# Attention with memory beside a sine and cosine layer: the entrance reordered, the gate row spread by products, and products that compute nothing

## What was changed

The betas are loaded as one row on one partition, ahead of the weights. Their sigmoid is formed on that row by ScalarE, split by VectorE into three bf16 parts, and three products with a row of ones (`gate_spread`) put it on all partitions. Both halves of Wk are asked for ahead of x of segment 1. The first layer norm runs by stages: statistics of both halves of the rows, then the normalisation of both, then the transposes of both. The casts, the gates and the new `keep_busy` (products of the identity with a tile of zeros, whose result nothing reads; `Zn` records 2n of them) move into the lists of steps -1 and 0; the second half of Wq is cast by ScalarE instead of VectorE, and the second half of Wk by VectorE instead of ScalarE. In `shift_rows` a branch that no step of this kernel takes is removed.

```diff
@@ the tiles
-    m_sb = sbt("m_sb", [128, 256], BF16)
+    still = sbt("still", [128, 512], BF16)
@@ the loads
     load_x(0)
-    for n in range(3):
+    T["betas"] = sp.dma(lambda e: e.dma_start(lns[0:1, 0:512], bet_d[0:1, :]), d_c[1])
+    for n in range(4):
         load_w(n)
-    T["betas"] = sp.dma(lambda e: e.dma_start(lns[:, 0:512], bet_d[0:1, :].broadcast_to([128, 512])), d_c[1])
-    load_w(3)
     load_x(1)
     for n in (4, 5):
         load_w(n)
...
+    T["still"] = pool.put(lambda e: e.memset(still[:, :], 0.0), sig=True)
...
     def gates():
-        act.after(T["betas"])
-        a = act.put(lambda e: e.activation(lns[:, 0:512], lns[:, 0:512], AF.Exp, scale=-1.0), sig=True)
+        row, parts = lns[0:1, 512:1024], rr[0][0:1, :]
+        hi, mid, low = parts[:, 0:512], parts[:, 512:1024], rr[1][0:1, 0:512]
+        act.after(T["betas"], T["pool0"])
+        a = act.put(lambda e: e.activation(row, lns[0:1, 0:512], AF.Exp, scale=-1.0), sig=True)
+        act.after(a)
+        a = act.put(lambda e: e.activation(row, row, AF.Ln, bias=gt[0:1, 0:1]), sig=True)
+        act.after(a)
+        a = act.put(lambda e: e.activation(row, row, AF.Exp, scale=-1.0), sig=True)
         dve.after(a)
-        b = dve.put(lambda e: e.tensor_scalar_add(lns[:, 0:512], lns[:, 0:512], 1.0), sig=True)
-        dve.after(b)
-        c = dve.put(lambda e: e.reciprocal(lns[:, 512:1024], lns[:, 0:512]), sig=True)
-        dve.after(c, T["pool0"])
-        dve.put(lambda e: e.tensor_scalar(omg[:, :], lns[:, 512:1024], -1.0, 1.0, ALU.mult, ALU.add))
-        g4 = lns[:, 512:1024].rearrange("p (j r c) -> p j r c", r=2, c=64)
+        a = dve.put(lambda e: e.tensor_copy(hi, row), sig=True)
+        dve.after(a)
+        a = dve.put(lambda e: e.tensor_tensor(row, row, hi, ALU.subtract), sig=True)
+        dve.after(a)
+        a = dve.put(lambda e: e.tensor_copy(mid, row), sig=True)
+        dve.after(a)
+        a = T["gparts"] = dve.put(lambda e: e.tensor_tensor(low, row, mid, ALU.subtract), sig=True)
+
+    def gate_spread():
+        hi, mid, low = rr[0][0:1, 0:512], rr[0][0:1, 512:1024], rr[1][0:1, 0:512]
+        pe.after(T["gparts"], T["pool0"], m0free[0])
+        for n, part in enumerate((hi, mid, low)):
+            t = pe.put(lambda e, part=part, n=n: e.matmul(M0[:, 0:512], ones_r[:, :], part,
+                                                          start=(n == 0), stop=(n == 2)), sig=(n == 2))
+        T["gspread"] = t
+        dve.after(t)
+        dve.put(lambda e: e.tensor_scalar(omg[:, :], M0[:, 0:512], -1.0, 1.0, ALU.mult, ALU.add))
+        g4 = M0[:, 0:512].rearrange("p (j r c) -> p j r c", r=2, c=64)
...
+    def keep_busy(n):
+        k = dunit()
+        pe.after(T["ident"], T["still"], dfree[k])
+        for i in range(2 * n):
+            t = pe.put(lambda e: e.matmul(Dp[k][:, 0:512], ident[:, :], still[:, :], start=True, stop=True),
+                       sig=(i == 2 * n - 1))
+        dfree[k] = t
...
+            if name[0] == "Z":
+                keep_busy(int(name[1:]))
+                continue
+            if name[0] == "G":
+                (gates, gate_spread)[int(name[1])]()
+                continue
...
-    enter = "q0 q1 q2 q3 st0 st1 lnsc k0 k1 k2 k3 lnsh af0 af1 cp ldx"
-    first = """s0 t0- t1- elk- q0 n- q1 W4a s1 elq- st0 q2 q3 W5d L0 s2 st1 k0 k1 s3 sh lnsc k2 k3 a0 sr v0- v1- a1
+    enter = "Z2 W0a W1a G0 q0 q1 q2 q3 Z4 W2a W3d G1 Z3 k0 k1 st0 st1 k2 k3 lnsc lnsh af0 af1 cp ldx"
+    first = """s0 t0- Z3 t1- Z2 elk- q0 n- q1 W4a s1 elq- st0 q2 q3 W5d L0 s2 st1 k0 k1 s3 sh lnsc k2 k3 a0 sr v0- v1- a1
...
+    keep_busy(10)
     for u in range(2):
         ln_stats(0, u)
         ln_scale(0, (u,))
+    for u in range(2):
         ln_shift(0, (u,))
         ln_affine(0, u)
+    for u in range(2):
         transp(0, u)
-    wcast(0, act)
-    wcast(1, dve)
-    gates()
-    wcast(2, act)
-    wcast(3, act)
     load_x(2)
     step(-1, enter)
```

More of the change, by code:

```diff
@@ L165, in build_nc @@
     d_k = [slot("d_k0"), slot("d_k1")]
-    d_m = slot("d_m")
     d_c = [slot(f"d_c{i}") for i in range(4)]
@@ L255, in gates @@
         gt3 = gt[:, :].rearrange("p (j c) -> p j c", c=65)
         dve.put(lambda e: e.tensor_copy(gt3[0:64, :, 0:64], g4[0:64, :, 0, :]))
-        T["g"] = dve.put(lambda e: e.tensor_copy(gt3[64:128, :, 0:64], g4[64:128, :, 1, :]), sig=True)
+        T["g"] = m0free[0] = dve.put(lambda e: e.tensor_copy(gt3[64:128, :, 0:64], g4[64:128, :, 1, :]), sig=True)
         pe.after(T["zin"], T["pool0"])
@@ L518, in shift_rows @@
         rows = qA[64:80, :].rearrange("p (h c) -> p h c", h=8)
[L519 to L527, removed]
+        act.after(t, T.get(("ST", a - 1)))
+        T["m", a] = m1free[0] = act.put(lambda e: e.activation(
+            rows, M1[64:80, 0:256].unsqueeze(1).broadcast_to([16, 8, 256]), AF.Identity), sig=True)
     rz3 = rz[:, :].rearrange("p (r j) -> p r j", r=2)
```

## The program it belongs to

```
xn   = layernorm(x)                      # x: 8 x 4096 x 1024, float32
q, k, v = xn @ Wq, xn @ Wk, xn @ Wv      # 8 heads of 64; segments of 256 rows
gate = sigmoid(betas)                    # 512 values, one per head and column of v
for each of 16 segments, with mem (64 x 64 per head, from 0) and z (from 1/64):
    sq  = elu(q) + 1;  att_mem = (sq @ mem) / (sq @ z)
    sk  = elu(k) + 1;  mem += sk.T @ v;  z += sum(sk)
    att = softmax(q @ k.T / 8) @ v
    out = gate * att_mem + (1 - gate) * att
y = x + out @ Wo + sqrt((xn @ cos(theta + theta_noise))**2 + (xn @ sin(phi + phi_noise))**2)
```

## The kernel as it stood

| | before |
|---|---|
| median of 3 runs, us | 594.26 (594.2 to 594.52) |
| the profiled execution: its own time / its span, us | 596.22 / 594.2 |
| spans of the 8 cores, us | 589.8 to 594.2 |
| mean granted TensorE clock, share of full speed | 0.965 to 0.974 |
| busy share TensorE / VectorE / ScalarE / GpSimd | 90% / 63% / 60% / 3% |
| chain that ended last: TensorE / ScalarE / VectorE / issue / DMA | 83% / 5% / 4% / 3% / 3% |

### Its profile

The page is one execution under the profiler, slowest core; times in us unless marked ns, Lnnn a source line. Parts: engine busy times, 40 slices in busy tenths (PEclk is TensorE's granted clock), DMA queues, the critical chain, the costliest instruction groups (busy, mean ns, idle before and its releaser), DMA issues.

```text
span 594.2 us, 10933 instructions; the slowest of 8 cores (589.8 to 594.2 us)
## 1 busy us (share of the span) xinstructions
PE 535.5 (90%) x3947; PEld 297.0 (50%) x4007; DVE 374.7 (63%) x606; ACT 354.5 (60%) x492; POOL 20.2 (3%) x31
## 2 busy tenths in 40 slices
PE   0578696997999999999999999999999999999994
PEld 0455454644546464555546464646464645544441
DVE  3546484656567767576757676776867674655632
ACT  1425476697856567475747475757565674647534
POOL 1012230100000000000000000000000000000000
PEclk9968988898999999999999999999999999999998
DMA  7999999973275667766677667677677575545341
GB/s 192 286 334 269 283 272 228 251 183 135 72 174 146 132 205 143 213 124 216 115 187 151 162 175 146 200 132 222 109 215 131 135 142 142 108 138 129 133 150 71
DMA packets 131237, 103.30 MB, mean 174 GB/s; under 512 B 108001, under 2 KB 111074, under 8 KB 131186
## 3 DMA queue, kind: packets, MB, share of 16 engines
q1 hardware_dynamic: 126306, 84.79, 56.4%
q0 software_dynamic: 4880, 17.83, 12.3%
HBM read 59.08 MB, written 16.78 MB: 128 GB/s over the span
## 4 chain that ended last, share of the span: by engine, by line
PE 83%; ACT 5%; DVE 4%; issue 3%; DMA 3%; SPq 1%; DVEq 0%; ACTq 0%
PE pd L656 35%; PE pd L362 19%; PE pd L636 9%; PE pd L451 9%; PE pm L477 4%; DMA cos_b<-wk 3%; PE pm L591 3%; ACT PT L578 1%; PE pm L540 1%; DVE nm L484 1%; PE pm L572 1%; PE pmem L558 1%; DVE t L599 1%; DVE st L312 1%; ACT Pn L492 0%
## 5 line engine op out<-in xcount | busy, mean ns | idle before, releaser
L656 PE MATMUL pd<-sin_b,xnT 128*128 128x512 bf16 x486 | 116.5, 379 | 1.5 <-ACT lns L670 0.2
L656 PE MATMUL pd<-cos_b,xnT 128*128 128x512 bf16 x495 | 115.6, 379 | 2.1 <-issue 1.8
L484 DVE TENSOR_REDUCE nm<-pm 128x4 f32<-128x1024 f32 x64 | 78.3, 1223 | 60.3 <-PE pm L477 60.2
L492 ACT ACTIVATE Pn<-pm,nm 128x256 bf16<-128x256 f32 x208 | 81.3, 477 | 24.4 <-DVE nm L484 24.1
L656 PEld LDWEIGHTS pd<-cos_b,xnT 128*128 128x128 bf16 x512 | 47.7, 98 | 55.4 <-issue 0.9
L656 PEld LDWEIGHTS pd<-sin_b,xnT 128*128 128x128 bf16 x512 | 47.1, 98 | 53.6 <-issue 3.0
L362 PE MATMUL pd<-xnT,wq_b 128*128 128x256 bf16 x512 | 68.2, 295 | 2.7 <-DVE wq_b L216 1.8
L362 PE MATMUL pd<-xnT,wk_b 128*128 128x256 bf16 x512 | 63.6, 285 | 3.3 <-ACT wk_b L214 3.3
L663 ACT ACTIVATE rr<-pd 128x1024 bf16<-128x1024 f32 x32 | 32.7, 1020 | 54.8 <-PE pd L656 54.8
L636 PE MATMUL pd<-wo_b,aT 128*128 128x512 bf16 x243 | 62.1, 380 | 0.8 <-ACT v L457 0.2
L362 PEld LDWEIGHTS pd<-xnT,wq_b 128*128 128x128 bf16 x512 | 52.3, 106 | 16.3 <-issue 7.4
(11 more groups left out here) (96 smaller groups left out, 502.7 us busy)
## 6 DMA issues: line engine op xcount, KB each, us to landing
x_sb<-x SPq DMA_DIRECT2D x32, 512.0 KB, 9.0
xr_sb<-x SPq DMA_DIRECT2D x16, 1024.0 KB, 6.8
y<-xr_sb SPq DMA_DIRECT2D x32, 512.0 KB, 3.0
xr_sb<-wq SPq DMA_DIRECT2D x2, 1024.0 KB, 12.1
cos_b<-wk SPq DMA_DIRECT2D x2, 1024.0 KB, 17.6
sin_b<-wv SPq DMA_DIRECT2D x2, 1024.0 KB, 18.5
stg<-th POOLq DMA_DIRECT2D x2, 1024.0 KB, 11.7
stg<-thn POOLq DMA_DIRECT2D x2, 1024.0 KB, 14.0
```

The lines of the kernel that those rows point to most:

```text
L484: T["nm", a] = m0free[0] = dve.put(lambda e: e.reduce_max(nm[:, o:o + 4], M0[:, :].rearrange("p (g c) -> p g c", c=256), axis=AX.X, negate ...
L492: t = act.put(lambda e, h=h, g=2 * bank + sl: e.activation(Pn[u][:, 256 * h:256 * h + 256], M0[:, 256 * g:256 * g + 256], AF.Exp, bias=nm[ ...
L656: t = pe.put(lambda e, kt=kt: e.matmul(Dp[k][:, 512 * half:512 * half + 512], xt[:, 256 * kt + 128 * u:256 * kt + 128 * u + 128], w_b[:, 1 ...
```

## Timing with the edit

Run time stayed within half a per cent, up by 0.24%.

The changed kernel takes 596.12 us (median of 16 runs, 594.31 to 597.22) against 594.32 of the kernel before beside it; the ratio is 1.0024, with a 95% interval of 1.0014 to 1.0034. It is slower by a quarter of a per cent, where a gain of over one per cent was forecast. (Times and ratios here leave out the executions in which one die ran at a lower clock and the time was some per cent longer.) The profiled execution took 596.08 us, with a span of 594.3 us on the slowest core, now core 5.

What follows compares the result with a forecast made beforehand. The entrance was taken as bound first by transfers (the wait for Wk), then by a half-speed TensorE. 4.7 us from an earlier end of K and some 2 from the held clock, together 6.7 us, gave 587.5 us, range 584.3 to 591.5.

Steps and rivals of the forecast that it cites:

- 4.7 us off: Entrance, up to the end of segment 0's K products: with Wk landing earlier they end at 30.4 instead of 35.1 us.
- the staged layer norm lies in pauses and counts as nothing: Entrance: the layer norm by stages, like the gates' row work and spread by products, lies in pauses; counted as nothing.
- Wk lands at 26.4 us and bounds the K products: Kernel before, first segment: Wk's second half lands at 26.4 us, its cast takes 1.9, K products run 28.6 to 35.1.
- the cast of Wk behind Q's evictions is the new limit: ScalarE, first segment: Q ends at 22.5 us, two evictions to 24.6, Wk's cast to 26.5, then K products to 30.4.
- the added products hold the clock up: TensorE, entrance: products that only keep it busy hold the clock; K takes 3.8 us, next Q products bring some 2 more.
- the first Q products, which I had put at 3.8 us: Segment 0's 32 Q products: 6.2 us before, 3.8 at the full clock, from near 18.7 to 22.5 us.
- the 2 us forecast: Segment 1's Q products: they start at half speed, 1.87 us for 8; the held clock saves some 2 us more.
- The way to the other side: Entrance: clock drops, Q ends near 25 us, cast near 29, K starts later, added products delay the rest: about 596; slower 0.08.

## Looking back

### Why the prediction was wrong

The prediction was 587.5 us, with 584.3 to 591.5 as its range, and a chance of 0.86 for faster; measured were 596.12 us, 0.24% slower. Two steps of it failed. It put at nothing what lies between the K products of the first segment and the Q products of the next, and that stretch grew by 2.6 us; this is what made the kernel slower. And it took 4.7 us off ahead of that stretch, a saving that one core promised and the mean of the eight did not show.

**The main cause.** The change moved two small ScalarE operations of segment 1's layer norm (0.30 and 0.20 us) behind the two evictions of K in ScalarE's queue, by moving one name in a list. Their input was ready while ScalarE was idle, and they ran 2.4 us later than they could have (34.61 instead of 32.18 us on core 5). All of segment 1 hangs on them. From the end of K to the next Q products the cores took 6.2 us before and 8.8 after (means of eight cores). With that one name put back and all else as changed, the stretch was 5.5 us and the kernel took 590.3 us, ratio 0.9931 (0.9914 to 0.9948) to before. With the two operations delayed by two further copies the stretch was 11.5 us and the kernel took 597.9 us. In the kernel before, the same move alone lengthened the stretch from 6.2 to 8.3 us and made it slower by 0.17% (0.06 to 0.27), though only on the slowest core: in the mean of the cores the spans stayed equal (589.5 and 589.6 us). So the longer stretch is shown in both kernels, and its full price in the changed one.

That the run with the name put back lies in the predicted range is in part luck. Its next Q products begin at 37.1 us, as in the kernel before (37.2): nothing of the 4.7 us is there. Its gain arises behind, 1.7 us by the first memory update of segment 0 and some 2.3 us more by the first products with the cosine weights.

**That the staged layer norm lies in pauses and counts as nothing.** This is the step that made a loss of the change. I read the staging of the first layer norm in the diff, and not that `lnsc`, the name that records the two operations of the second, had gone from ahead of the K products to behind them. The rows that showed it as a wait (the operation running at 31.9 us, ahead of K's eviction at 35.2, on core 0 of before) were in the timeline.

**That Wk lands at 26.4 us and bounds the K products, which run at half speed to 35.1 us.** This is the largest error in size. It was true of the slowest core, whose page I read. On three more cores K waited for Wk until 28.6 or 28.7 us; the other four started it at 24.5 to 25.4 us, with its cast behind a wait for the transfer of 0.2 to 0.7 us. K ran slowly on that core and one other, in 6.56 and 5.12 us; on six it took 3.65 or 3.66. After the change the cast of Wk's second half starts at 21.7 to 23.8 us. That is 3.2 to 4.8 us earlier on the four late cores, and from 0.5 us earlier to 1.3 us later on the others. The end of K forecast for the changed kernel, 30.4 us, was near the 31.1 measured as a mean; but the 35.1 from which it was taken was one core's, and the mean before was 31.0. So I had taken 4.7 us off, and the mean moved by +0.2; the latest end of K on any core moved from 35.1 to 32.7. The runs that share either entrance up to there agree: the mean end of K was 29.9 us with the two operations moved in the kernel before, and 31.6 and 31.0 with them put ahead or still later in the changed one.

**That the cast of Wk behind Q's evictions is the new limit, and K starts at 26.5 us.** This was right in mechanism. K started at 25.5 to 29.0 us, mean 27.5, behind two evictions and the cast of 1.91 us. With the two operations put ahead, and besides the cast put ahead of the evictions and the added products there left out, K started at 24.4 us and the kernel took 589.7 us, 0.6 us below the run with the two operations alone put ahead; the two intervals overlap, so what the earlier K is worth isn't shown.

**That the added products hold the clock up.** This was right for K, at 3.65 us on all cores, and for the next Q products, where 8 took 1.04 us instead of 1.86 to 1.87. In the longer pause between the two the clock fell all the same, on all eight cores, and rose again ahead of the next Q. It was wrong for the first Q products, which I had put at 3.8 us: they took 5.0 on average. On five cores TensorE waits 2.9 to 3.8 us for Wq's cast just ahead of them, and the granted clock falls to 0.5 between 0.3 us ahead of the end of that wait and 1.2 us behind it. The Trainium skill, "TensorE: Matmul & The Clock Gate", section "HAM oscillation — how this bites in real kernels", says that a wait between groups of matmuls can leave the next group at the low clock; on these five cores the trace agrees (core 4: after 3.77 us of waiting, 5.32 us for 32 products, the clock at 0.5 from 18.8 to 22.2 us). On core 5 the clock had fallen already at 13.7 us, ahead of its wait of 2.10 us, and 32 products took 6.34 us. On the two cores that waited least, 0.9 and 1.2 us, it had risen again ahead of them, and they took 3.65 us. Without any added products the kernel took 599.2 us, 3.1 us more than with them: they were the one part whose worth was larger than I had thought.

**The sum as measured**, in means of eight cores: the end of K +0.2 us instead of -4.7, the stretch behind it +2.6 instead of nothing, so the next Q begins 2.7 us later (37.2 to 39.9); the held clock gives 1.7 us of it back by the first memory update (57.1 to 58.2), near the 2 us forecast.

**The way to the other side that the prediction named**, 596 us by a clock that doesn't stay up, came close in time, half by accident. Its first steps came true on the slowest core, core 5: Q ended near 25 us (24.8), the cast behind its evictions near 29 (28.7), and K started half a microsecond later than on the slowest core of before. But K then ran at the full clock and ended 2.4 us earlier, and what delayed the rest were the two small operations and not the added products, without which the stretch still took 8.25 us.

**What stays open.** Putting the two operations ahead gave 5.8 us, of which the delay itself explains 2.8 (the next Q at 37.1 instead of 39.9, means of the cores). In the profiled executions a further 1.8 us arises between the first memory update and the first products with the cosine weights, where both programs are the same, and goes with the granted clock: from 90 to 120 us it is 0.85 in the mean of the cores of the changed kernel and 0.95 with the two operations ahead, and over the whole span, in all executions counted, 0.969 (16 of them) and 0.976 (4). Why the clock falls there less often in one kernel than in another wasn't settled. It doesn't simply follow the place of the two operations: moving them behind in the kernel before shortened that way too, by 2.6 us in the profiled execution.

### What to carry to other kernels

Where an engine works off one queue in the recorded order, a diff that moves a name in a list moves waits: for each small operation that other engines hang on, see what now stands ahead of it, and whether that is ready later than the operation's own input. Read the wait that a change is to remove on all cores, and not on the slowest alone; half of them may not have it. When a change has several parts, one run with each suspect put back finds a good change hidden behind a bad move: here the change without one moved name was worth 0.7%, and the name cost more than that, a part of it by way of the granted clock.

### What the runs showed of the hardware

Products whose result nothing reads pay on TensorE where pauses would let the clock fall: 32 K products took 3.65 us behind them and 5.59 on average without them. They didn't always carry over a pause that came after them: the first Q products took 5.2 to 6.3 us on the six cores that waited 2.1 to 3.8 us for Wq's cast, and 3.65 us on the two that waited 0.9 and 1.2 us. Core 5 of the changed kernel, and then of the run with the two layer norm operations put back ahead of K's evictions, windows (us, PE, PEld, DVE, ACT, POOL, clock, DMA, GB/s):
```profile
60.00:90.00 30.00, 25.03 (x227) 15.78 (x220) 20.39 (x41) 18.16 (x17) 6.56 (x7) 0.83 1.06 272
90.00:120.00 30.00, 24.62 (x198) 15.73 (x199) 15.46 (x28) 20.05 (x17) 2.41 (x2) 0.83 1.06 229
```
```profile
60.00:90.00 30.00, 24.22 (x218) 15.49 (x217) 20.83 (x39) 18.91 (x17) 7.82 (x9) 0.84 1.06 272
90.00:120.00 30.00, 25.75 (x238) 15.66 (x236) 17.24 (x33) 24.82 (x20) 2.41 (x2) 0.98 1.06 243
```
A shift of some 3 us in the entrance went with another granted clock 50 us later, 0.98 instead of 0.83 from 90 to 120 us on this core, 0.95 instead of 0.85 in the mean of the eight. That the shift causes it isn't shown. Here the stretch behind gave 1.8 us on top of the 2.8 of the entrance, so the size of such a change isn't read from the entrance alone.
